# The down product in Strassen's form: seven quarter products instead of eight, from unit 4 on

### What is the reference?

```python
x = x + layernorm(attn(layernorm(x)))
x = x + layernorm(ffn(layernorm(x)))

def ffn(x, w_gate, w_up, w_down):          # hidden 3072, model 1024, int weights * (1/127)
    gate = einsum('bsd,hd->bsh', x, w_gate / 127)
    up   = einsum('bsd,hd->bsh', x, w_up / 127)
    h = silu(gate) * up
    return einsum('bsh,dh->bsd', h, w_down / 127)
```

### What does the change do?

From unit 4 on the down product takes `h` (hidden by tokens) and `wd` (hidden by model columns) in quarters: the even or odd chunk of each of the 12 pairs of hidden chunks, times the first or second 256 tokens, or the first or second 512 columns. Seven products of 2 x 12 matmuls of 128x512 replace the eight outputs of 24. Four of the seven weight operands are kept in `wd`, two of them overwritten in unit 4 by their differences or sums (`down_weights`); three are computed in units 1 to 3, stored in device memory and streamed in 18 blocks of 256 KB per unit through the slots of the gate and up blocks. VectorE forms five sums of quarters of `h`, each in two operations of 1,536 columns, and puts the seven products together in ten operations of 128x512. The first outputs are complete after the sixth product, the others after the seventh, so `ln4` of the first two tiles and `fin` of all four move into the first group of the next unit; a second buffer `yy` holds the two other tiles.

```diff
+DPAIRS = HCN // 2
+KEPT = (3, 2, 5, 7)
+STREAMED = (1, 4, 6)
+WBLOCKS = len(STREAMED) * DPAIRS // 2
+UBLOCKS = GROUPS * BLOCKS + WBLOCKS
+LATE_PAIRS = (0, 1, 2, 3, 4, 5, 6, 8, 9, 10, 11, 7)
...
+        y = ...; yy = E(nc.sbuf_tensor("yy", [128, 2 * D], F32))
+        dX, dR, dQ = (pf[1], pf[2]), (pa[2], pf[0]), (pa[0], pa[1])
...
 SyncE
+                def load_down_block(p, i, j):
+                    n = down_block_no(p, i, j)
+                    eng.wait_ge(t_b, n - SLOTS + 1)
...
+                    eng.dma_start(
+                        out=block_slot(n), in_=scr_w[DPAIRS // 2 * STREAMED.index(i) + j]).then_inc(d_b[n % SLOTS], 16)
...
 TensorE
+                def kept_product(p, i):
+                    for t in range(2):
+                        for c, m in enumerate(LATE_PAIRS):
+                            if i == 3 and t == 0 and c == DPAIRS - 1:
+                                eng.wait_ge(v_h, h_done(p))
+                            ins = eng.matmul(
+                                down_bank(i, t)[:], tokens(i, m, t), kept_weights(i, m),
+                                start=(i < 4 and c == 0), stop=(c == DPAIRS - 1), skip_group_check=True)
+                        ins.then_inc(t_d, 1)
+                def streamed_product(p, i):
+                    for j in range(DPAIRS // 2):
...
+                        for m in (2 * j, 2 * j + 1):
+                            for t in range(2):
+                                ins = eng.matmul(
+                                    down_bank(i, t)[:], tokens(i, m, t), half(w, m % 2), ...)
+                        ins.then_inc(t_b, 1)
+                def down_products(p):
...
+                    kept_product(p, 3)
+                    eng.wait_ge(v_hs, 10 * q + 2)
+                    kept_product(p, 2)
+                    eng.wait_ge(v_hs, 10 * q + 4)
+                    streamed_product(p, 1)
+                    eng.wait_ge(a_d2, 2 * q + 2)
+                    streamed_product(p, 4)
+                    eng.wait_ge(v_du, 2 * q + 2)
+                    eng.wait_ge(v_hs, 10 * q + 8)
+                    kept_product(p, 5)
+                    eng.wait_ge(v_dw, 2 * q + 2)
+                    eng.wait_ge(v_hs, 10 * q + 6)
+                    streamed_product(p, 6)
+                    eng.wait_ge(a_y, evicted(p) + 4)
+                    eng.wait_ge(v_hs, 10 * q + 10)
+                    kept_product(p, 7)
...
-                    for m in range(4 if p == 0 else 0, 8):
-                        down(p, m)
+                    if p >= ST:
+                        down_products(p)
+                    else:
+                        for m in range(4 if p == 0 else 0, 8):
+                            down(p, m)
...
 VectorE
+                def sum_2(p, m0, m1):
...
+                    eng.wait_ge(v_h, h_done(p))
+                    eng.tensor_tensor(
+                        h_sum(xs, m0, m1), h_quarter(1, 0, m0, m1), h_quarter(1, 1, m0, m1), ALU.add).then_inc(v_hs, 1)
...
                     if p >= ST:
                         groups(p)
+                        sum_2(p, 0, 6)
+                        sum_2(p, 6, 12)
+                        sum_1(p, 0, 6)
+                        sum_1(p, 6, 12)
                         if more:
                             x2(a, 2)
                             ln3(a, 1)
                             x2(a, 3)
                             ln3(a, 2)
                             ln3(a, 3)
-                        ln4(p, 0)
+                        diff_6(p, 0, 6)
+                        diff_6(p, 6, 12)
+                        for t in range(2):
+                            down_u(p, t)
+                        sum_5(p, 0, 6)
+                        sum_5(p, 6, 12)
                         if a + 1 < units:
                             ln1(a + 1, 0)
-                            ln1(a + 1, 1)
-                        fin(p, 0)
+                        for t in range(2):
+                            down_w(p, t)
                         if a + 1 < units:
-                            ln1(a + 1, 2)
-                            ln1(a + 1, 3)
+                            for j in (1, 2, 3):
+                                ln1(a + 1, j)
+                        diff_7(p, 0, 6)
+                        diff_7(p, 6, 12)
                         if more:
                             xs_sums(a)
-                        for j in (1, 2):
-                            ln4(p, j)
+                        for t in range(2):
+                            down_r(p, t)
+                        for t in range(2):
+                            down_22(p, t)
+                        ln4(p, 2)
+                        if more:
+                            down_11(p, 0)
+                            ln4(p, 3)
+                            down_11(p, 1)
+                            continue
...
```

More of the change, by code:

```diff
@@ L174, in build_nc @@
         v_o = sem("vo")
+        v_hs = sem("vhs")
+        v_wd = sem("vwd")
+        v_du = sem("vdu")
+        v_dw = sem("vdw")
+        v_dr = sem("vdr")
+        v_d22 = sem("vd22")
+        v_d11 = sem("vd11")
         a_x1 = sem("ax1")
@@ L185, in build_nc @@
         a_t = sem("at")
+        a_d2 = sem("ad2")
         g_ch = sem("gch")
@@ L219, in sum_no, with own_sums @@
         def sum_no(m, i):
-            return 5 * ORDER.index(m) + i
+            return SUMS.index(("q", m, i))
+        def own_sums(m):
+            n = sum_no(m, 0)
+            after = ORDER.index(m) + 1
+            return range(n, sum_no(ORDER[after], 0) if after < len(ORDER) else len(SUMS))
         def staged(n):
@@ L303, in h_done, with pos, y_tile, evicted @@
             return HCN * ST + 5 * (GROUPS * (p - ST) + (GROUPS - 1 if m is None else m)) + i
+        def pos(p, j):
+            return j if p < ST else (j + 2) % 4
+        def y_tile(p, j):
+            t = yy if p >= ST and j >= 2 else y
+            return t[:, D * (j % 2):D * (j % 2) + D]
+        def evicted(p):
+            return 8 * min(p, ST) + 4 * max(p - ST, 0)
+        def h_quarter(i, j, m0, m1):
+            t = h[:].rearrange("p (m c s) -> p m c s", c=2, s=512)
+            return t[:, m0:m1, j, 256 * i:256 * i + 256]
+        def wd_quarter(i, j, m0, m1):
+            t = wd[:].rearrange("p (m c d) -> p m c d", c=2, d=D)
+            return t[:, m0:m1, i, 512 * j:512 * j + 512]
+        def h_sum(t, m0, m1):
+            return t[:, 256 * m0:256 * m1].rearrange("p (m s) -> p m s", s=256)
         def xh_slot(j):
@@ L344, in keep_sums @@
                 def keep_sums(m):
-                    for i in range(5):
-                        n = sum_no(m, i)
+                    for n in own_sums(m):
+                        i = SUMS[n][-1]
+                        dst = scr_w[i] if SUMS[n][0] == "d" else scr_s[m, 1 + i if i < 4 else 6]
                         eng.wait_ge(v_ks, n + 1)
-                        eng.dma_start(out=scr_s[m, 1 + i if i < 4 else 6], in_=staged(n)).then_inc(d_ks[n % 4], 16)
+                        eng.dma_start(out=dst, in_=staged(n)).then_inc(d_ks[n % 4], 16)
                 def load_block(p, m, i):
@@ L532, in _ @@
                     reload = a % 4 == 3 and a + 1 < units
-                    if p >= ST and more:
-                        l2(a, 0, 2)
-                        l2(a, 2, 2)
+                    if p >= ST:
+                        if more:
+                            l2(a, 0, 2)
+                            l2(a, 2, 2)
+                            l3(a, 0, 2)
+                            l3(a, 2, 2)
                         if reload:
@@ L542, in _ @@
                             load_wo((a + 1) // 4)
-                        l3(a, 0, 2)
-                        l3(a, 2, 2)
+                        if p + 2 < units:
+                            l1(p + 2, 0, 2)
+                            l1(p + 2, 2, 2)
+                        l4(p, 2, 2)
+                        if more:
+                            l4(p, 0, 2)
+                        else:
+                            l4(p, 0)
+                            l4(p, 1)
+                        continue
                     if 0 < p < ST and more:
@@ L801, in down @@
                     else:
                         eng.wait_ge(v_h, HCN * p + 23 + m // 2)
[L803 to L806, removed]
+                    for kc in range(HCN):
+                        if m == 0 and kc == HCN - 1:
                             eng.wait_ge(v_h, h_done(p))
-                        ins = eng.matmul(*down_step(m, kc), start=(i == 0), stop=(i == HCN - 1))
+                        ins = eng.matmul(*down_step(m, kc), start=(kc == 0), stop=(kc == HCN - 1))
@@ new lines, in streamed_product @@
+                def streamed_product(p, i):
+                    for j in range(DPAIRS // 2):
+                        n = down_block_no(p, i, j)
+                        w = block_slot(n)
+                        eng.wait_ge(d_b[n % SLOTS], 16 * (n // SLOTS + 1))
+                        for m in (2 * j, 2 * j + 1):
```

(70 more changed lines are left out.)

198 lines of the change are left out of this document (154 added, 44 removed).

### What does the profiler show before the change?

How to read it: one execution, slowest core, us unless ns; L and a number is a source line. 1 busy time by engine, 2 the same in 40 slices (tenths; PEclk the granted TensorE clock), 3 DMA queues, 4 the chain that set the end, 5 groups by cost and what they waited for, 6 DMA issues and landing times.

```text
span 2242.3 us, 42271 instructions; the slowest of 8 cores (2218.0 to 2242.3 us)
## 1 busy us (share of the span) xinstructions
PE 2181.1 (97%) x12978; PEld 1250.7 (56%) x12978; DVE 1369.1 (61%) x2477; ACT 752.4 (34%) x1151; POOL 323.3 (14%) x782
## 2 busy tenths in 40 slices
PE   6999999899999999999999999999999999999997
PEld 4544344344457465665656556565665756566573
DVE  6534544634548667585766758566575766758452
ACT  3323223132233333424333343433424343332321
POOL 4222011020100202012020110203011020200100
PEclk9999999999999999999999999999999999999999
DMA  9998868878559475686848658487775847556470
GB/s 199 155 198 171 201 126 161 212 159 189 164 144 267 114 238 152 196 247 152 248 109 244 188 165 265 116 238 166 208 221 141 262 105 246 169 180 211 122 231 38
DMA packets 292762, 410.24 MB, mean 183 GB/s; under 512 B 137792, under 2 KB 141888, under 8 KB 292544
## 3 DMA queue, kind: packets, MB, share of 16 engines
q1 hardware_dynamic: 157568, 325.13, 47.5%
q0 software_dynamic: 16128, 52.44, 15.0%
q10 hardware_dynamic: 118848, 29.98, 7.2%
HBM read 378.09 MB, written 52.43 MB: 192 GB/s over the span
## 4 chain that ended last, share of the span: by engine, by line
PE 79%; DMA 6%; DVE 5%; issue 3%; ACT 2%; ACTq 1%; POOL 1%; SPq 0%; DVEq 0%; POOLq 0%
PE pf L808 23%; PE pf L704 17%; PE pf L715 13%; PE pa L704 7%; PE pa L596 7%; PE pf L688 5%; PE pf L692 5%; PE pa L661 2%; DMA scr_s<-stage 1%; DMA gu<-wgu 1%; DVE bn L901 1%; DVE bn L902 1%; PE pf L820 1%; DMA xs<-scr_gu 1%; ACTq L1302 1%
## 5 line engine op out<-in xcount | busy, mean ns | idle before, releaser
L808 PE MATMUL pf<-wd_sb,h 128*128 128x512 bf16 x2976 | 644.9, 379 | 0.0
L808 PEld LDWEIGHTS pf<-wd_sb,h 128*128 128x128 bf16 x2976 | 291.0, 98 | 348.4
L704 PE MATMUL pf<-xs,gu 128*128 128x256 bf16 x3072 | 384.3, 272 | 5.3 <-ACT y L1405 5.3
L715 PE MATMUL pf<-xT,gu 128*128 128x512 bf16 x1536 | 362.8, 379 | 1.1 <-DMA gu<-scr_gu 1.1
L704 PEld LDWEIGHTS pf<-xs,gu 128*128 128x128 bf16 x3072 | 298.6, 98 | 68.0 <-issue 19.1
L445 POOL TENSOR_SCALAR stats<-stats 128x1 f32<-128x1 f32 (+2 forms) x158 | 50.8, 321 | 1600.7 <-DVE stats L904 1583.4
L715 PEld LDWEIGHTS pf<-xT,gu 128*128 128x128 bf16 x1536 | 150.2, 98 | 158.0 <-issue 1.3
L1129 DVE TENSOR_TENSOR x<-y,x 128x1024 f32<-128x1024 f32 x64 | 78.4, 1225 | 223.5 <-ACT y L1410 223.5
L1370 ACT ACTIVATE silu<-uw 128x256 bf16<-128x256 f32 x192 | 79.8, 416 | 342.8 <-DVE uw L1043 218.7
L596 PE MATMUL pa<-xT,wqkv_sb 128*128 128x512 bf16 x736 | 171.6, 379 | 3.4 <-DMA wqkv_sb<-wqkv 2.4
L984 DVE TENSOR_TENSOR h<-silu,pf 128x512 bf16<-128x512 bf16 x96 | 65.9, 686 | 159.6 <-PE pf L692 118.7
(11 more groups left out here) (102 smaller groups left out, 2701.4 us busy)
## 6 DMA issues: line engine op xcount, KB each, us to landing
gu<-scr_s SPq DMA_DIRECT2D x672, 256.0 KB, 4.3
gu<-scr_gu SPq DMA_DIRECT2D x192, 256.0 KB, 4.2
x<-x SPq DMA_DIRECT2D x64, 512.0 KB, 6.7
out<-x SPq DMA_DIRECT2D x64, 512.0 KB, 6.1
gu<-wgu POOLq DMA_DIRECT2D x48, 512.0 KB, 11.9
wqkv_sb<-wqkv POOLq DMA_DIRECT2D x12, 512.0 KB, 10.5
gux<-wgu POOLq DMA_DIRECT2D x12, 512.0 KB, 10.0
wd_sb<-wd POOLq DMA_DIRECT2D x24, 256.0 KB, 29.6
```

The costliest lines, as they stand in the source:

```text
L704: ins = eng.matmul(bank[:, 256 * g:256 * g + 256], w[:, o:o + 128], rhs[:, c, :], start=(i < 3 and g == 0 and c == 0), stop=(c == 3), skip ...
L715: ins = eng.matmul(bank[:], w[:, 128 * kc:128 * kc + 128], half(xT3, kc), start=(kc == 0), stop=(kc == KC - 1))
L808: ins = eng.matmul(*down_step(m, kc), start=(i == 0), stop=(i == HCN - 1))
```

### How long did it take before?

| | before |
|---|---|
| median of 3 runs | 2240.18 us (2236.02 to 2240.53) |
| span of the profiled execution, slowest core | 2242.3 us |
| TensorE matmul busy | 2181.1 us (97%) |
| VectorE busy | 1369.1 us (61%) |
| ScalarE busy | 752.4 us (34%) |
| GpSimd busy | 323.3 us (14%) |
| down matmuls (line 808) | 2976 of 128x512, 379 ns each by the profile |
| DMA, mean over the span | 183 GB/s |
| TensorE share of the chain that ended last | 79% |
| mean granted TensorE clock, cores 0 to 7 | 0.994 to 0.998 |

### What did the forecast say?

TensorE was taken to bound the kernel where the change acts: 2240 - 62 for matmuls left out + 5 for late sums or blocks + 3 for units 1 to 4 + 1.5 for a longer tail = about 2187 us, range 2177 to 2212 us.

### Did it help?

The kernel now needs 10.8% more time.

The changed kernel takes 1.108 times as long as the kernel before (95% interval 1.103 to 1.112); the profiled execution took 2491.9 us, with core spans from 2445.8 to 2490.3 us. The medians of all executions are 2517.6 us against 2238.4 us; they hold executions in which one die ran slower, the ratios given here do not. (The down product shown in the earlier trace rows, starting at 1399 us, is that of unit 9, not 7 as its line says. The stage of after that starts at 1527 us is the same unit's.)

What follows compares the result with a forecast made beforehand.

Steps and rivals of the forecast that it cites:

- the 62 us for the matmuls left out: Down stage, TensorE: 24 fewer matmuls of 0.216 us in each of 12 units, 5.2 us per unit, 62 us in all.
- VectorE's order operation by operation: Down stage: about 36 us of VectorE work against 36.3 us, no slack, yet each sum followed in order arrives in time.
- priced waits at their length: TensorE waiting for late sums or blocks: an allowance of 0.4 us per unit.
- DMA share of 32%: Streamed blocks: the 18 blocks fall where the DMA engines are 32% busy.
- VectorE's sums of `h`, priced at 0.93 us: Down stage, VectorE: ten sums of 1,536 columns, each estimated at 0.93 us from five sums of 1,024 in 3.10 us.
- The strongest case named for slower: VectorE's strided sums of h at half rate: 9 us more per unit, 6 us stopping TensorE; 2250 us; slower overall 0.05.
- 3 us for units 1 to 4: Units 1 to 4: an allowance of 3 us added to the forecast time.

### Why was the prediction wrong?

The forecast was 2187 us; the kernel took about 2480 us, 10.8% more than before instead of 2.4% less.

**The main cause is ScalarE's instruction queue in the down stage.** Beside its activations it issues eight transposing DMAs there, each of 1.23 us or more, so a tile takes 2.8 us of the queue (1.24 us of activation, then the issue) and eight tiles over 22 us. The new products need two copies and four evictions from that same queue at fixed points: the fourth product can't start before the second is copied, nor the seventh before the fifth is evicted. TensorE waited 101.9 us for the latter and 28.9 us for the former. When SyncE issued the transposes in place of ScalarE, on top of later stores, these waits shrank to 5.1 us, the down stages fell from about 50 to 37.2 to 38.4 us (two of them to 47 and 50), and the time fell by about 148 us, to 1.009 times the kernel before. A new order of the same queue gained only 13 us, and no streamed blocks only 33 us, with 91.1 us of the seventh product's wait left. The changed kernel shows it within itself too: with eight transposes in ScalarE's queue most down stages took 47.8 to 54.1 us, with four 39.5 us, with none 36.4 us (VectorE's work falls as well in the last two).

**The step that failed: of the 62 us for the matmuls left out, "all of it lies on the path that sets the end, as long as nothing else now ends last".** The prediction followed VectorE's order operation by operation and had no term for ScalarE, which now ended last; with SyncE issuing the transposes the kernel took about 148 us less. The numbers at hand for ScalarE, 34% of the span and 17.1 busy of 41.5 us in the down stage, leave out the DMA issues. The timeline of the kernel before shows what the share hides: ScalarE began its tiles 8.1 us into the stage and issued its last transpose 40.4 us in, of 41.4. It had the time because no product of the stage waited for an eviction; over the whole run TensorE stood 5.3 us for one. The change made the stage shorter (36.3 us of matmuls), put four VectorE sums of about 0.9 us each ahead of the statistics that ScalarE's tiles need, so that it began 11.8 us in, and turned evictions into conditions for the next product.

**A second wait was not in the sum: SyncE's stores.** The residual additions moved into the next unit's first group, and the stores of two tiles stayed behind the loads of 12 blocks. In each group stage SyncE waits up to 14.9 us for the addition, and the next block waits behind it. The chain of work of the changed kernel shows it in unit 10's groups (start us, length us): the addition ends, SyncE issues the stores and then the block, which lands 6.78 us later, and TensorE goes on at 1602.69 us.

```profile
1594.06 1.23 DVE x L1403
...
1595.35 0.34 SPq L389
...
1595.78 6.78 DMA gu<-scr_gu
```

Over the whole run the late block cost 69.6 us of waiting. With the stores moved behind 27 blocks, the kernel took 1.075 instead of 1.108 times the kernel before, about 72 us less.

**Most waits cost more than their length.** After the wait of 3.77 us before the fourth product in unit 9, the granted clock was 0.50 for the next 5 us, the lower of the two levels, 1.2 GHz, and matmuls came at 0.43 us instead of 0.216. After each wait of the seventh product (4.3 to 17.9 us) its 24 matmuls took 6.8 to 8.2 us instead of 5.3, and after each wait for the late block the next eight took 3.57 us instead of 1.89. After seven of the ten waits of the fourth product (2.7 to 3.2 us) the matmuls came at the full rate at once. The matmuls' busy time was 68.7 us above what their number gives at the full rate (2187.6 against 2118.9 us) in the changed kernel, and 20.5 us (2139.4 - 2118.9) with the later stores and SyncE's issues. The prediction priced waits at their length. The Trainium skill, "TensorE: Matmul & The Clock Gate", Part 1, names the same two levels and makes the rate depend on how busy the engine has been; the windows of unit 9 agree (0.50 for 5 us after the wait, 1.00 later in the stage).

**The two long stages.** In units 6 and 10 the projection weights' loads meet the transposes, and one issue held ScalarE for 25.3 us; the stages took 73.8 and 71.7 us. In unit 6, from 1062 to 1100 us, the transposes took a median of 27.0 us to land and the weights' loads 24.6 us, against 9.8 us for the same loads before. In the kernel before they left these stages at 41.4 and 42.6 us. Without streamed blocks the stages took 58.2 and 57.8 us, without transposes (and with the stores later) 38.6 and 37.4. The changed kernel also sets `dynamic_dma_scratch_size=8192`, which the diff does not show and the kernel before leaves at its default. All runs of the changed kernel have it, so it does not lengthen the stages by itself, but whether it has a part where loads and transposes meet was not tested. The prediction took its DMA share of 32% from a stage without that load.

**What was right.** The 24 matmuls do leave the path at 0.216 us each: with the transposes left out and the stores later the down stages took 36.3 to 38.6 us against 41.4, near the 36.3 that the matmuls give. VectorE's sums of `h`, priced at 0.93 us, take 0.91 us (two in 1.80 to 1.82), and VectorE kept up. The strongest case named for slower, sums at half rate and 2250 us, did not occur; the slowness came from engines that it gave no term.

**A term that was too small.** "3 us for units 1 to 4": the sums of the down weights made units 0 to 3 end 10.6 us later, with VectorE waiting for a free staging slot and TensorE for VectorE (two waits of 6.5 and 4.3 us in unit 3), and the overwritten weights held the first product of unit 4 up by 3.1 us. Even with the stores later and the eight transposes of each unit left out the kernel took 1.001 times the kernel before: 44 us saved in the down stages, 25 us given back in the group stages and 12 us in the first units. Together that is 7 us saved; the two profiled spans differ by 9.2 us (2242.3 and 2233.1), and the timed runs show no difference clear of noise. Of the 25 us, the waits shown for `uw` and for blocks are 12.4 and 11.5 us; how much of the rest is slower clock after them was not measured.

### What carries over to other kernels?

Before shortening a stage, lay out every engine's queue in order for that stage, with the issue of DMAs as work of the engine that issues them; busy shares leave it out. When an operation becomes a condition for the next matmuls, ask what stands before it in its own queue, and when a result moves later, ask what waits for it in a queue that others need. Price a wait on TensorE above its length: here slower matmuls followed 24 of the 31 waits for ScalarE and for the late block.

### What did the runs show of the hardware?

Issuing a transposing DMA of 128x1024 in bf16 held the issuing engine for 1.22 to 1.25 us (medians), on ScalarE as on SyncE, and far longer under load: up to 7.3 us in the kernel before, 25.3 us in the changed one, 14.6 us on SyncE. The Trainium skill, "DMA: Bandwidth & Descriptors", section "Issuing engines are not separate DMA queues", says that issuing from several engines saves only the sequencer's time to initiate a DMA, usually small relative to the DMA itself. Here it was not small: 1.23 us against 3.1 us to land, eight times per stage, and moving it to another engine gave about 148 us.

Streamed blocks of 256 KB beside the transposes raised the median landing of the feed-forward operand's transposes from 3.1 to 7.3 us; without the blocks it was 3.1 us again. Those of the attention operand went from 3.1 to 4.9 us, and without the blocks to 4.3 us.
